# Each quarter's strips on 32 partitions of their own, and 64 merged pairs of taps instead of 96

### What does this kernel compute?

```python
def _ln_c(v, eps=1e-6):            # over the 128 channels; _ln_t is the same over a token's 128 values, eps=1e-5
    m = jnp.mean(v, axis=1, keepdims=True)
    s = jnp.var(v, axis=1, keepdims=True)
    return (v - m) / jnp.sqrt(s + eps)

# P: the 3x3 patches of the image, (16, 128*9, 784); Wc: (128, 128*9)
def chunk_fn(wc):
    return jnp.sum(jnp.abs(wc[None, :, :, None] - P[:, None, :, :]), axis=2)
neg_l1 = -jax.lax.map(chunk_fn, Wch)
...
x = x + _L0_conv_ref(_ln_c(x), L0_conv_W)      # value: neg_l1, the L1 distance of patches and filters
t = t + _L0_ffn_ref(_ln_t(t), ...)             # spectral filter over the tokens
x = x + _L1_conv_ref(_ln_c(x), ...)            # 3x3 convolution
t = t + _L1_ffn_ref(_ln_t(t), ...)             # mixture of experts
```

### What does the change do?

The table of merges loses one of its three entries, so that every second filter keeps a merged pair: 64 of 128 filters instead of 96. A turn of four filters in each group then takes 34 steps instead of 33, the stage 272 steps instead of 264, and the plan of tiles is made anew by the same rule. In all four normalisations the strips of quarter q are gathered on partitions 32q to 32q + 3 instead of 4q to 4q + 3; root and reciprocal work on 128 partitions instead of 32; the table for spreading stands on four groups of 32 partitions, filled by four copies; and the spreading matmuls go strip by strip over the quarters instead of quarter by quarter, each with the 32 partitions of its quarter as its rows.

```diff
@@ -71,9 +71,9 @@
 
 
 TAP_ORDER = (4, 3, 5, 7, 1, 6, 8, 0, 2)
-MERGES = {1: (3, 0), 2: (4, 1), 3: (5, 2)}
+MERGES = {1: (3, 0), 3: (5, 2)}
 TURN = GROUPS
-STEPS_PER_TURN = TURN * TAPS - (TURN - 1)
+STEPS_PER_TURN = TURN * TAPS - len(MERGES)
 STEPS = PER_GROUP // TURN * STEPS_PER_TURN
 ACT_TILE, DVE_TILE, DVE_MERGE = 1.45, 0.93, 1.70
 DVE_MATRIX, DVE_EXTRA = 1.1, 0.03
@@ -212,10 +212,10 @@
         m = Mem(nc, ctx, tag)
         self.const, self.eps, self.stat, self.source, self.inner = const, eps, stat, source, inner
         if room is None:
-            self.sq, self.sd = m.sb("sq", [128, QUARTERS, HALF])[:], m.sb("sd", [RG, STRIP])[:]
+            self.sq, self.sd = m.sb("sq", [128, QUARTERS, HALF])[:], m.sb("sd", [128, STRIP])[:]
         else:
             self.sq = room[:, 0:QUARTERS * HALF].rearrange("p (q t) -> p q t", q=QUARTERS)
-            self.sd = room[0:RG, QUARTERS * HALF:QUARTERS * HALF + STRIP]
+            self.sd = room[:, QUARTERS * HALF:QUARTERS * HALF + STRIP]
         self.mean_ok, self.centred, self.squared, self.var_ok, self.sd_ok, self.rs_ok, self.spread, self.normed = m.sems(
             "mean_ok centred squared var_ok sd_ok rs_ok spread normed")
 
@@ -230,18 +230,19 @@
         for q in range(QUARTERS):
             pe.wait_ge(self.squared, q + 1)
             for i in range(STRIPS):
-                row = STRIPS * q + i
-                mm = pe.matmul(self.stat[0][0:RG, 0:STRIP], self.const["gather"][:, RG - 1 - row:2 * RG - 1 - row],
-                               self.sq[:, q, strip(i)], start=(row == 0), stop=(row == QUARTERS * STRIPS - 1))
+                mm = pe.matmul(self.stat[0][RG * q:RG * (q + 1), 0:STRIP], self.const["gather"][:, RG - 1 - i:2 * RG - 1 - i],
+                               self.sq[:, q, strip(i)], start=(i == 0), stop=(i == STRIPS - 1))
         mm.then_inc(self.var_ok, 1)
         hold_clock(pe, self.const, self.stat[QUARTERS - 1], HOLD_NORM)
 
     def pe_spreads(self, pe):
         pe.wait_ge(self.rs_ok, 1)
-        for q in range(QUARTERS):
-            for i in range(STRIPS):
-                mm = pe.matmul(self.stat[q][:, strip(i)], self.const["spread"][:, STRIPS * q + i], self.sd, start=True, stop=True)
-            mm.then_inc(self.spread, 1)
+        for i in range(STRIPS):
+            for q in range(QUARTERS):
+                rows = slice(RG * q, RG * (q + 1))
+                mm = pe.matmul(self.stat[q][:, strip(i)], self.const["spread"][rows, i], self.sd[rows], start=True, stop=True)
+                if i == STRIPS - 1:
+                    mm.then_inc(self.spread, 1)
 
     def act_squares(self, act):
         for q in range(QUARTERS):
@@ -250,7 +251,7 @@
 
     def act_roots(self, act):
         act.wait_ge(self.var_ok, 1)
-        act.activation(self.sd, self.stat[0][0:RG, 0:STRIP], ACT.Sqrt, bias=self.const["eps"][0:RG, self.eps:self.eps + 1])\
+        act.activation(self.sd, self.stat[0][:, 0:STRIP], ACT.Sqrt, bias=self.const["eps"][:, self.eps:self.eps + 1])\
            .then_inc(self.sd_ok, 1)
 
     def dve_centre(self, dve):
@@ -435,8 +436,10 @@
             norm.dve_centre(dve)
             dve.wait_ge(ident_in, 16)
 
-            dve.tensor_copy(const["spread"], const["ident"][0:RG, 0:QUARTERS * STRIPS, None].to_broadcast([RG, QUARTERS * STRIPS, C]))\
-               .then_inc(spread_ok, 1)
+            for q in range(QUARTERS):
+                rows = slice(RG * q, RG * (q + 1))
+                dve.tensor_copy(const["spread"][rows], const["ident"][rows, RG * q:RG * q + STRIPS, None].to_broadcast([RG, STRIPS, C]))\
+                   .then_inc(spread_ok, 1)
             dve.wait_ge(w_in, 16)
             dve.tensor_scalar(neg[:], w[:], -1.0, None, ALU.mult).then_inc(neg_ok, 1)
             norm.dve_invert(dve)
@@ -579,7 +582,7 @@
             hold_clock(pe, const, norm.stat[QUARTERS - 1], HOLD_START)
             norm.pe_means(pe, [(x_in[b], 16) for b in range(B)])
             norm.pe_variances(pe)
-            pe.wait_ge(spread_ok, 1)
+            pe.wait_ge(spread_ok, QUARTERS)
             norm.pe_spreads(pe)
             pe.wait_ge(tables_ok, 2)
 
@@ -1432,7 +1435,7 @@
         m = Mem(nc, ctx, "k")
         spread = m.sb("spread", [128, QUARTERS * STRIPS, C])[:]
         const = {"ident": m.sb("ident", [128, 128]), "mean": m.sb("mean", [128, 128]), "eps": m.sb("eps", [128, 2]),
-                 "gather": m.sb("gather", [128, 2 * RG - 1]), "spread": spread[0:RG]}
+                 "gather": m.sb("gather", [128, 2 * RG - 1]), "spread": spread[:, 0:STRIPS]}
         x = m.sb("x", [128, B, T])
         parts_stored, late_out = m.sems("parts_stored late_out")
         rows_in = [m.sem(f"rows_in{i}") for i in range(len(ROW_GROUPS))]
```

### What did one profiled run look like?

How to read it: one execution, slowest core, us unless ns; L and a number is a source line. 1 busy time by engine, 2 the same in 40 slices (tenths; PEclk the granted TensorE clock), 3 DMA queues, 4 the chain that set the end, 5 groups by cost and what they waited for, 6 DMA issues and landing times. The chain is left out here.

```text
span 1178.9 us, 28039 instructions; the slowest of 8 cores (1172.4 to 1178.9 us)
## 1 busy us (share of the span) xinstructions
PE 1097.6 (93%) x12641; PEld 624.0 (53%) x12641; DVE 923.6 (78%) x1106; ACT 885.9 (75%) x840; POOL 17.5 (1%) x118
## 2 busy tenths in 40 slices
PE   6999989999999999999999999998799999989996
PEld 5455457566444455445555544565455555546642
DVE  5999999999999999999999999755466666603221
ACT  4999989999999999999999999824355655500220
POOL 1000000000000000000000000000000000200010
PEclk8999989999999999999999999998899999989998
DMA  6001004000002100001200000089211111269976
GB/s 167 2 3 41 2 2 99 2 2 2 1 2 52 49 1 2 2 1 31 71 2 1 2 2 2 28 222 228 94 31 31 34 30 49 51 181 339 336 241 212
DMA packets 27137, 78.01 MB, mean 66 GB/s; under 512 B 4094, under 2 KB 13248, under 8 KB 24920
## 3 DMA queue, kind: packets, MB, share of 16 engines
q1 hardware_dynamic: 25498, 74.30, 22.3%
q10 hardware_dynamic: 1072, 1.10, 0.3%
q0 software_dynamic: 448, 0.80, 0.3%
HBM read 66.75 MB, written 9.44 MB: 65 GB/s over the span
## 5 line engine op out<-in xcount | busy, mean ns | idle before, releaser
L628 PE MATMUL a_acc<-a_diff,a_selectors 128*32 128x378 f32 (+3 forms) x8448 | 689.8, 481 | 42.4 <-ACT a_diff L407 22.0
L407 ACT ACTIVATE a_diff<-a_z,a_neg 128x1512 f32<-128x1512 f32 (+2 forms) x496 | 715.7, 1535 | 14.1 <-PE a_acc L628 8.6
L628 PEld LDWEIGHTS a_acc<-a_diff,a_selectors 128*32 128x32 f32 x8448 | 383.2, 110 | 346.5 <-issue 164.2
L540 DVE TENSOR_SCALAR a_diff<-a_z,a_w 128x1458 f32<-128x1458 f32 (+2 forms) x464 | 429.9, 989 | 7.0 <-PE a_acc L628 6.3
L552 DVE SCALAR_TENSOR_TENSOR a_diff<-a_z,a_w,a_diff 128x1512 f32<-128x1512 f32 x96 | 170.4, 1789 | 0.7
L937 PEld LDWEIGHTS bm_gp<-h_hats,k_mat 128*128 128x128 bf16 x2048 | 95.8, 99 | 87.5 <-ACT h_gf L1030 45.0
L937 PE MATMUL bm_gp<-h_hats,k_mat 128*128 128x96 bf16 (+1 forms) x2048 | 115.0, 210 | 11.7 <-ACT h_gf L1030 6.6
L543 DVE TENSOR_SCALAR a_diff<-a_z,a_w 128x1568 f32<-128x1568 f32 x96 | 97.8, 1033 | 4.8 <-PE a_acc L628 4.3
L998 DVE COPY h_gf<-bm_gp 128x384 f32<-128x384 f32 (+1 forms) x128 | 66.7, 561 | 42.0 <-PE bm_gp L937 34.2
L998 DVE COPY bm_gf<-bm_gp 128x384 f32<-128x384 f32 (+1 forms) x128 | 67.0, 561 | 33.6 <-PE bm_gp L937 33.2
L1030 ACT ACTIVATE bm_gf<-bm_gp 128x384 f32<-128x384 f32 (+1 forms) x128 | 58.2, 496 | 45.8 <-PE bm_gp L937 45.6
(11 more groups left out here) (224 smaller groups left out, 473.3 us busy)
## 6 DMA issues: line engine op xcount, KB each, us to landing
k_w1a<-in_w SPq DMA_DIRECT2D x10, 2048.0 KB, 21.4
a_cand<-in_mat SPq DMA_DIRECT2D x4, 2048.0 KB, 17.2
k_mat<-scratch_mat_parts SPq DMA_DIRECT2D x16, 512.0 KB, 29.1
k_mat<-in_w SPq DMA_DIRECT2D x4, 2048.0 KB, 45.3
scratch_mat_parts<-a_mpart SPq DMA_DIRECT2D x4, 768.0 KB, 7.4
scratch_utab<-h_gf SPq DMA_DIRECT2D x5, 576.0 KB, 12.9
bm_uc<-scratch_utab SPq DMA_DIRECT2D x5, 576.0 KB, 4.9
k_mat<-in_idft SPq DMA_DIRECT2D x2, 1274.0 KB
```

Of the source, the lines that this page charges most:

```text
L407: act.activation(placed(n, g, t), image(t), ACT.Relu, bias=neg[:, t.j, t.tap, g:g + 1]).then_inc(act_tile, 1)
L540: dve.tensor_scalar(placed(n, g, t), image(t), scalar, None, ALU.max).then_inc(dve_tile, 1)
L628: mm = pe.matmul(to, selectors[:, t.j * PER_GROUP:(t.j + 1) * PER_GROUP], at, start=(n == 0), stop=(n == STEPS - 1), skip_group_check=True)
```

### What were the times without the change?

| | us |
|---|---|
| time, median of 3 runs (lowest to highest) | 1191.82 (1190.42 to 1194.69) |
| the profiled execution's own time | 1180.68 |
| its span on the slowest core | 1178.9 |
| TensorE matmuls busy | 1097.6 (93%) |
| VectorE busy | 923.6 (78%) |
| ScalarE busy | 885.9 (75%) |
| matmuls of the distance stage, first to last start | 25.6 to 765.7 |
| spreading matmuls of the four normalisations, first start | 17.2, 774.6, 1072.0, 1109.2 |

### What did the forecast say?

The prediction took the makers of tiles, ScalarE and VectorE, to set the pace of the distance stage, with TensorE close behind after the change. It summed 1191.8 - 8 (stage) - 2 (normalisations) to about 1182 us, range 1170 to 1195.

### Did it help?

The kernel now needs 1.5% less time.

The changed kernel takes 1175.41 us, median of 4 runs, beside 1192.88 us of the kernel before: a ratio of 0.9853 with a 95% interval from 0.9828 to 0.9878, so 1.5% or 17.5 us faster. One of the four runs took 1229.38 us, with the cores of one die at a granted clock of 0.90 to 0.92, and is left out of the ratio, and in each of the other three one pair of cores (6 and 7 in the profiled one) stood at 0.96 against about 0.98 of the rest and took some 17 us longer, in the profiled one nearly all of it in the spectral stage (300 us against 285). The page after is of core 6; the rest is read from cores 0, 1, 3 and 4 or from medians of the eight cores.

A forecast was written before the change was run, and what follows sets the result against it.

The forecast's parts named there:

- The makers set the pace of the distance stage: Distance stage: ScalarE (715.7 us in tiles) and VectorE (698.1 us) set the pace, while TensorE has 42.4 us of idle time.
- Fewer pairs shift work from the makers to TensorE: Distance stage: 32 merged pairs given back take 11.5 us off ScalarE and 22 us off VectorE; TensorE gains some 20.3 us.
- Of ScalarE's 11.5 us, 8 would be seen: Distance stage: of ScalarE's 11.5 us less work, 8 us counted as gain, since four sets of tiles can't hide every unevenness.
- Slower through TensorE as the limit of every step: Distance stage: TensorE limits every step, half its added 20.3 us lands on the path, spreads don't overlap: 1205 us; slower 0.13.
- The normalisations would bring 2 us: Four normalisations: overlapping spreading matmuls save about 0.7 us in each, 3 us in all, of which 2 us is counted.
- the case of no overlap: Normalisations: spreading matmuls on different groups of 32 rows don't overlap, the first scaling waits 3 us, each normalisation loses 0.8 us.

### Why was the prediction right in the stage and too small in the normalisations?

The main cause of the 17.5 us is two gains of about equal size. The distance stage went from 740.1 to 730.8 us because its makers of tiles, ScalarE and VectorE, were relieved; with the new table of merges alone the kernel took 0.9915 of its time (0.9900 to 0.9930). The four normalisations went from 14.0, 11.5, 11.9 and 11.3 us to 11.6, 9.4, 10.0 and 9.3 us because matmuls on different groups of 32 partitions overlap; with the new normalisations alone it took 0.9923 (0.9906 to 0.9939). The time of 1175.4 us lies within the range given (1170 to 1195) and below the forecast of 1182.

**The makers set the pace of the distance stage: right.** Both kernels were also run with a quarter of TensorE's sums left out in that stage. TensorE then idled for 150 to 170 us, and the stage shortened only to 735.8 us (before) and 722.1 us (changed). From 400 to 700 us ScalarE was busy for 100.00 of 100 us in either kernel.

**Fewer pairs shift work from the makers to TensorE: right, and near in size.** The planning rule worked gave 488 tiles to ScalarE and 536 to VectorE, and these are the counts of the trace. ScalarE's busy time fell by 8.9 us where 11.5 was worked out, VectorE's by 21.0 where 22 was.

**Of ScalarE's 11.5 us, 8 would be seen: near, partly by luck.** The stage got 9.3 us shorter, but not as one term with a discount. With a quarter of TensorE's sums left out in both kernels, the stage fell by 13.7 us, more than ScalarE's work. The likely reason, which no run isolates, is that early in the stage VectorE sets the pace (99 of 100 us busy between 100 and 200 us, ScalarE 91): there VectorE's larger relief counts, and ScalarE's share rose to 96 us. Against that, what this quarter of the sums adds to the stage doubled, from 4.3 to 8.7 us. The forecast had neither term; its 8 us came near their difference.

**Slower through TensorE as the limit of every step: did not come, but it is the next wall.** With 32 pairs instead of 64 the stage took 727.2 us, only 3.6 us less, with TensorE busy for 100.00 of 100 us.

**The normalisations would bring 2 us: the step that failed.** The mechanism was right, groups of 32 rows do overlap, but the term was mis-sized: it measured 8.5 us in the four, and 1.9 us more came in the convolution behind the third. Three things made it too small. First, the forecast added the whole of the new spreads (1.5 us, a figure worked out from no row; they took 1.15) to the four scalings; the first scaling in fact starts 1.17 us after the first spread, as it always did, and the four then run back to back in 1.98 us. That piece went from 4.41 to 3.15 us, 1.26 us instead of 0.7. Second, the gathers were left out of the sum. In the changed kernel each quarter's gathers write 32 partitions of their own, and in the trace those of one quarter overlap those of the next: they take 2.15 us instead of 2.90, and the root comes 0.75 us sooner after the last square. No run separates the gathers' partitions from the other edits of the normalisation; the trace alone shows this piece. Third, the 3 us so found were cut to 2 for the case of no overlap. With the interleaved order of the spreads undone and the new rows kept, the spreads took 2.72 us instead of 1.15 and the normalisations at most 0.2 us more: the rows do it, hardly the order.

The Trainium skill, page "TensorE: Matmul & The Clock Gate", section "Measured speedup vs the span model", gives a measured speedup of 3.07 times for four matmuls of 32 rows and 512 columns packed by rows. The trace agrees: 3.81 / 1.15 = 3.3 times for the spreads of 98 columns.

**The convolution's 1.9 us were in no term.** Before, the granted clock fell to 0.60 and 0.55 for two stretches of 2 us right behind the spreads, close to the lower of its two levels, 1.2 GHz; TensorE had run 3.8 us of spreads on 32 rows just ahead. After, it stays at 1.00. With the new normalisations alone the convolution took 24.1 us on all eight cores; with the old ones and the new merges it took 26.0 us on four cores and 24.3 on four. Behind the second and fourth normalisations the clock fell in the same way on all eight cores before (a mean of 0.50 to 0.65 over the 4 us behind the spreads); after, it still fell within 8 us on five and three of them, but later. So the new spreads go along with fewer and later dips, and with none in the convolution, but what triggers them was not taken apart.

**Not settled:** the spectral stage and the rest after the last normalisation are 1.3 and 1.4 us longer in the median of the cores, which is less than their scatter of 3 to 5 us between cores.

### What carries over to other kernels?

When a layout puts small products on partition groups of their own, go through every matmul that reads or writes them: here the gathers, which nobody had to interleave, gave over a third of what each normalisation gained because one quarter's last products overlap the next one's first. When work is moved from the engine at the limit to one with idle time, the gain per unit shrinks as the second nears its limit (9.3 us for the first 32 pairs, 3.6 for the next); leaving out part of one engine's work shows how much of the stage it holds.

### What did the runs show of the hardware that was not expected?

Spreads in the old order, four strips on the same rows one after another, still gained from the new rows: up to 7 were active in 0.1 us against 4 before, and all 32 took 2.72 instead of 3.81 us. And 8 more steps of the distance stage, which take TensorE 20.3 us at its gapless rate, added only 9.4 us to its busy time: by estimate from that rate, some 19 us of the 689.8 us busy before were time in which matmuls did not follow one another at it.
